# First projection into the turn's banks, second at once, small copies on ScalarE, and squares behind their own chunk

### What does this kernel compute?

```python
zxbcdt = hidden_states @ in_proj_w.T           # gate | x, B, C | dt
xBC = silu(causal_conv(xBC, 4 taps) + bias)    # x: 128 heads of 64; B, C: 8 groups of 128
dt = softplus(dt + dt_bias)
xs, Adt = x * dt, A * dt                       # A = -exp(A_log)
A_cumsum = cumsum(Adt) within a chunk
Y_diag = (C B^T * exp(segment_sum(Adt))) xs    # inside a chunk
states, Y_off = ...                            # carried from chunk to chunk
y = (Y_diag + Y_off + D * x) * silu(gate)
y = y * rsqrt(mean(y * y over a group's 1024 channels) + eps) * norm_w
out = y @ out_proj_w.T
```

### Which lines change?

The first x projection (of B) goes into pw instead of px, so the second one, into px, runs directly behind the first z projection. The first taps of B and C have a function of their own; C's are summed in `y[:, 3, :]`, B's in `u`. ScalarE makes one square of the softplus and the four copies of dt and its sums; the maximum moves ahead of the wait for the exponentials. In each group B's transposes go between the two halves of the z projection. The squares of a chunk are summed behind that chunk's own product, instead of two chunks' behind each even one.

```diff
         pw = ctx.enter_context(nc.psum_tensor("pw", [P, CH, P], F32))
         pw_st = pw[:, 0:BATCH * NST, :].rearrange("p (b c) n -> p b c n", b=BATCH)
         po = pd[:, :, :].rearrange("p (r a) n -> p r (a n)", r=2)
+        px_first = pw[:, :, :].rearrange("p (b c) n -> p b (c n)", b=BATCH)
 
         merge_ps0 = px[:, :, :].rearrange("p b (k n) -> p (b k) n", n=2 * P), pz[:, 0, :]
...
             load_w(2)
             e.wait_ge(wdt_lo_ok, done(1))
             e.wait_ge(wdt_hi_ok, done(1))
-            e.wait_ge(dt_cp, done(3))
+            e.wait_ge(dt_cp, done(2))
             e.dma_start(acum_scr, y[:, 4, :]).then_inc(s_scr, 16)
             e.wait_ge(s_scr, 16)
 
...
                 e.wait_ge(taps, done(3 * m))
                 project(px, wx_hi, wx_lo).then_inc(pe_x, 1)
 
-            def project_z(m, n_z, n_c):
+            def project_z(m, n_z, n_c, before=None):
                 e.wait_ge(wz_hi_ok, done(m + 1))
                 e.wait_ge(wz_lo_ok, done(m + 1))
                 e.wait_ge(z_ok, done(n_z))
                 e.wait_ge(tapsc, done(3 * n_c))
-                project(pz, wz_hi, wz_lo, steps=STEPS[:-1])
+                project(pz, wz_hi, wz_lo, steps=STEPS[:-1], before=before)
 
             def project_z_end():
 
...
 
             project(po, y_hi[:, 0, 0:KH, :], y_lo[:, 0, 0:KH, :], steps=[(b, k) for k in range(KH) for b in range(BATCH)],
                     before=split_wait).then_inc(pe_dt, 1)
-            project_x(0)
+            e.wait_ge(wx_hi_ok, done(1))
+            e.wait_ge(wx_lo_ok, done(1))
+            project(px_first, wx_hi, wx_lo).then_inc(pe_x, 1)
             project_z(0, 0, 0)
             project_z_end()
+            e.wait_ge(wx_hi_ok, done(2))
+            e.wait_ge(wx_lo_ok, done(2))
+            project(px, wx_hi, wx_lo).then_inc(pe_x, 1)
 
             e.wait_ge(s_par, 16 * 7)
             e.wait_ge(sp, done(NSP))
             for c in range(CH):
                 e.transpose(pd[:, c, :], y[:, 7, c * P:(c + 1) * P], ident).then_inc(pe_dtT, 1)
-            for c in range(CH):
-                e.transpose(pw[:, c, :], y[:, 6, c * P:(c + 1) * P], ident).then_inc(pe_dtT, 1)
-
             e.wait_ge(dt_cp, done(1))
             for c in range(CH):
                 mm = e.matmul(pd[:, c, :], xs[:, c, :], triu, start=True, stop=True)
             mm.then_inc(pe_cum, 1)
-            e.wait_ge(dt_cp, done(2))
+            e.wait_ge(taps, done(3))
+            for c in range(CH):
+                e.transpose(pw[:, c, :], y[:, 6, c * P:(c + 1) * P], ident).then_inc(pe_dtT, 1)
+            e.wait_ge(dt_cp, done(3))
             for c in range(CH):
                 mm = e.matmul(pw[:, c, :], triu, xs[:, c, :], start=True, stop=True)
             mm.then_inc(pe_cum, 1)
...
                 e.matmul(pw[:, r * CH // 2, 0:2], ysum[:, r, :], ones,
                          start=True, stop=True).then_inc(pe_var, 1)
 
-            project_x(1)
-
 
             def lora_13(i, ps):
                 e.wait_ge(m_fhi, done(i + 1))
...
             def group(g, last):
                 m0, n0 = g * (TPG + 1), g * TPG
 
-                e.wait_ge(x_ok, done(m0 + 1))
-                e.wait_ge(ms_ok, done(g * CH))
-                e.wait_ge(e2_off, done(n0))
-                e.wait_ge(dt_cp, done(4))
-                for c in range(CH):
-                    mm = e.transpose(pw[:, c, :], xT[:, c * P:(c + 1) * P], ident)
-                mm.then_inc(pe_tb, 1)
-                project_z(m0 + 1, n0, g + 1)
+                def turn_b(b, k):
+                    if (b, k) == (1, 0):
+                        e.wait_ge(x_ok, done(m0 + 1))
+                        e.wait_ge(ms_ok, done(g * CH))
+                        e.wait_ge(e2_off, done(n0))
+                        e.wait_ge(dt_cp, done(4))
+                        for c in range(CH):
+                            mm = e.transpose(pw[:, c, :], xT[:, c * P:(c + 1) * P], ident)
+                        mm.then_inc(pe_tb, 1)
+
+                project_z(m0 + 1, n0, g + 1, turn_b)
                 project_z_end()
                 e.wait_ge(btok_ok, done(g + 1))
                 e.wait_ge(c_ok, done(g + 1))
...
                     out_chunk(g, q, c, c % 2)
                     if c == 0:
                         e.wait_ge(e2_off, done(n + 1))
-                    if c % 2 == 0:
-
                         e.wait_ge(ms_ok, done(q))
-                        squares(q, 0)
-                        squares(q + 1, 1)
+                    if c >= 2:
+                        e.wait_ge(ms_ok, done(q - 1))
+                    squares(q, c % 2)
                     if last and c >= 3:
                         turn_h(c - 3, (0, 1))
 
...
                 e.wait_ge(s_wz, 16 * (m + 1))
                 e.wait_ge(pe_z, done(m))
                 e.activation(wz_hi[:, :, :], wz_raw[:, :, :], ACT.Copy).then_inc(wz_hi_ok, 1)
+
+            def first_taps_alone():
+
+                e.wait_ge(par_ok, done(2))
+                e.wait_ge(pe_x, done(1))
+                e.activation(u[:, :].rearrange("p (b t) -> p b t", b=BATCH), px_first, ACT.Identity,
+                             bias=convx[:, 0:1, TAPS], scale=convx[:, 0:1, TAPS - 1]).then_inc(tap0, 1)
+                e.wait_ge(h_hi_ok, done(KH))
+                e.wait_ge(h_lo_ok, done(KH))
+                e.wait_ge(pe_z, done(1))
+                e.activation(y[:, 3, :].rearrange("p (b t) -> p b t", b=BATCH), pz[:, :, :], ACT.Identity,
+                             bias=convc[:, 0:1, TAPS], scale=convc[:, 0:1, TAPS - 1]).then_inc(tap0c, 1)
 
             def first_tap(m, n_c):
                 e.wait_ge(pe_x, done(m + 1))
...
                     e.wait_ge(pe_out, done(q))
                 e.activation(thx[:, :], u[:, :], ACT.Tanh).then_inc(th_x, 1)
 
-            def tanh_c(g):
+            def tanh_c(g, src):
                 e.wait_ge(tapsc, done(3 * (g + 1)))
                 e.wait_ge(pe_off, done(g * TPG))
-                e.activation(CT[:, :], u[:, :], ACT.Tanh).then_inc(th_c, 1)
+                e.activation(CT[:, :], src, ACT.Tanh).then_inc(th_c, 1)
 
             def tanh_z(m, k, q):
                 e.wait_ge(pe_z, done(m + 1))
...
             e.wait_ge(c_half, done(2))
             e.activation(y[:, 7, :], y[:, 5, :], ACT.Tanh, bias=hv[:, 3:4], scale=-0.5).then_inc(dt_exp, 1)
             split_x(1)
+            e.wait_ge(dt_exp, done(2))
+            e.wait_ge(sp, done(4))
+            e.activation(y[:, 5, :], y[:, 6, :], ACT.Square).then_inc(sp_sq, 1)
+            first_taps_alone()
             split_z(1)
-            e.wait_ge(par_ok, done(2))
-            first_tap(0, 0)
+            e.wait_ge(pe_dtT, done(CH))
+            e.activation(xs[:, :, :], pd[:, :, :], ACT.Copy).then_inc(dt_cp, 1)
+            e.wait_ge(pe_cum, done(1))
+            e.activation(y[:, 4, :].rearrange("p (c n) -> p c n", n=P), pd[:, :, :], ACT.Copy).then_inc(dt_cp, 1)
+            e.wait_ge(pe_dtT, done(2 * CH))
+            e.activation(dt_tok[:, :, :], pw[:, :, :], ACT.Copy).then_inc(dt_cp, 1)
             tanh_x(0)
-            first_tap_c(0)
-            tanh_c(0)
-            first_tap(1, 1)
+            tanh_c(0, y[:, 3, :])
+            e.wait_ge(pe_cum, done(2))
+            e.activation(a_tok[:, :, :], pw[:, :, :], ACT.Copy).then_inc(dt_cp, 1)
+            first_tap(1, 0)
             split_x(2)
             split_z(2)
             tanh_z(1, 0, 0)
...
 
             def taps_x(m, which=(0, 1, 2)):
                 e.wait_ge(tap0, done(m + 1))
-                add_taps(px, lambda i: convx[:, ds(m, 1), i], taps, 3 * m, which)
+                add_taps(u[:, :], px, lambda i: convx[:, ds(m, 1), i], taps, 3 * m, which)
 
             def taps_c(g, which=(0, 1, 2)):
                 e.wait_ge(tap0c, done(g + 1))
-                add_taps(pz, lambda i: convc[:, ds(g, 1), i], tapsc, 3 * g, which)
+                add_taps(u[:, :], pz, lambda i: convc[:, ds(g, 1), i], tapsc, 3 * g, which)
 
             def silu_x(m, n):
                 e.wait_ge(th_x, done(m + 1))
...
                 e.wait_ge(y_diag, done(n))
                 e.scalar_tensor_tensor(xT[:, :], thx[:, :], 1.0, u[:, :], ALU.add, ALU.mult).then_inc(x_ok, 1)
 
-            def silu_c(g):
+            def silu_c(g, src):
                 e.wait_ge(th_c, done(g + 1))
-                e.scalar_tensor_tensor(CT[:, :], CT[:, :], 1.0, u[:, :], ALU.add, ALU.mult).then_inc(c_ok, 1)
+                e.scalar_tensor_tensor(CT[:, :], CT[:, :], 1.0, src, ALU.add, ALU.mult).then_inc(c_ok, 1)
 
             def silu_z(n, k):
                 e.wait_ge(th_z, done(n + 1))
...
             e.wait_ge(pe_dt, done(1))
             step(e.tensor_scalar(v, pd[:, :, :].rearrange("p c n -> p (c n)"), hv[:, 0:1], None, ALU.add))
             step(e.scalar_tensor_tensor(t5, v, -1.0, v, ALU.mult, ALU.min))
+            step(e.tensor_scalar(v, v, 0.0, None, ALU.max))
             e.wait_ge(dt_exp, done(2))
             step(e.scalar_tensor_tensor(t6, t7, 1.0, t6, ALU.add, ALU.mult))
```

(36 more changed lines are left out.)

### What did one profiled run look like?

One profiled execution on the slowest core, in us unless ns is written; L12 is line 12 of the kernel. 1 busy time (PEld: TensorE's weight loads), 2 busy tenths in 40 slices (PEclk: granted clock), 3 DMA queues, 4 the chain that ended last, 5 costly groups with the idle time before them and its releaser, 6 DMA issues.

```text
span 1813.4 us, 33153 instructions
## 1 busy us (share of the span) xinstructions
PE 1762.6 (97%) x10359; PEld 1482.5 (82%) x10359; DVE 1356.4 (75%) x1631; ACT 1127.0 (62%) x2125; POOL 722.7 (40%) x696
## 2 busy tenths in 40 slices
PE   6999999999999999999999999999999999799998
PEld 5788888888888888888888888888888888678877
DVE  6788868886888768886888688867888688764444
ACT  2788638873787458864887388837885488432221
POOL 1366215641556135522653156414661256323310
PEclk8999999999999999999999999999999999899999
DMA  4323103320333023211231122302330233102201
GB/s 143 113 101 106 58 35 110 109 81 7 108 107 112 7 69 121 99 40 52 104 121 58 35 94 108 98 6 87 112 113 17 76 98 107 48 16 80 79 20 41
DMA packets 58055, 140.43 MB, mean 77 GB/s; under 512 B 7120, under 2 KB 18672, under 8 KB 49840
## 3 DMA queue, kind: packets, MB, share of 16 engines
q1 hardware_dynamic: 58032, 140.13, 23.2%
HBM read 137.49 MB, written 2.62 MB: 77 GB/s over the span
## 4 chain that ended last, share of the span: by engine, by line
PE 87%; DVE 7%; issue 4%; ACT 1%; POOL 1%; DMA 0%; DVEq 0%; SPq 0%; POOLq 0%; ACTq 0%
PE pz L434 8%; PE pz L436 8%; PE pz L435 8%; PE px L434 7%; PE px L436 7%; PE px L435 7%; PE pd L511 6%; PE pd L534 6%; PE pd L536 5%; PE pd L535 5%; PE pw L521 5%; PE pw L500 4%; PE pw L491 3%; PE pd L706 1%; PE pd L707 1%
## 5 line engine op out<-in xcount | busy, mean ns | idle before, releaser
L767 ACT ACTIVATE L<-Ab,a_col 128x128 f32<-128x128 f32 x1024 | 307.8, 392 | 12.3 <-POOL a_col L1392 5.8
L984 DVE SCALAR_TENSOR_TENSOR u<-px,convx,u 128x1022 f32<-128x1022 f32 (+2 forms) x216 | 276.3, 1279 | 27.2 <-DVE u L984 10.0
L434 PE MATMUL pz<-hT_hi,wz_hi 128*128 128x512 f32 (+1 forms) x664 | 272.3, 410 | 0.9 <-DVE u L984 0.9
L434 PE MATMUL px<-hT_hi,wx_hi 128*128 128x512 f32 (+1 forms) x664 | 267.6, 403 | 0.9 <-DVE u L984 0.8
L436 PE MATMUL px<-hT_hi,wx_lo 128*128 128x512 f32 (+1 forms) x664 | 260.6, 393 | 0.0
L436 PE MATMUL pz<-hT_hi,wz_lo 128*128 128x512 f32 (+1 forms) x664 | 260.4, 392 | 0.0
L435 PE MATMUL pz<-hT_lo,wz_hi 128*128 128x512 f32 (+1 forms) x664 | 259.8, 391 | 0.0
L435 PE MATMUL px<-hT_lo,wx_hi 128*128 128x512 f32 (+1 forms) x664 | 259.1, 390 | 0.0
L1020 DVE TENSOR_TENSOR L<-L,G 128x1024 f32<-128x1024 f32 x128 | 167.6, 1348 | 90.8 <-ACT L L779 90.8
L534 PE MATMUL pd<-wo_hi,y_hi 128*128 128x512 f32 x512 | 204.8, 400 | 0.0
L295 POOL TENSOR_TENSOR xsd<-xs,w_st 128x384 f32<-128x384 f32 x126 | 102.2, 832 | 252.7 <-DVE xs L1026 252.7
(11 more groups left out here) (168 smaller groups left out, 3621.9 us busy)
## 6 DMA issues: line engine op xcount, KB each, us to landing
Ab<-acum_scr SPq DMA_DIRECT2D x64, 1024.0 KB, 4.7
wx_raw<-in_wpair SPq DMA_DIRECT2D x73, 256.0 KB, 3.0
wz_raw<-in_wpair SPq DMA_DIRECT2D x73, 256.0 KB, 3.1
wo_raw<-in_wo SPq DMA_DIRECT2D x64, 256.0 KB, 2.6
wx_raw<-in_w1T SPq DMA_DIRECT2D x10, 256.0 KB, 2.9
wz_raw<-in_w3T SPq DMA_DIRECT2D x10, 256.0 KB, 2.9
wo_raw<-in_w2T SPq DMA_DIRECT2D x10, 256.0 KB, 3.0
y<-in_hT SPq DMA_DIRECT2D x4, 512.0 KB, 7.0
```

The costliest lines, as they stand in the source:

```text
L434: e.matmul(ps[0:rows, b, :], w_hi[:, k, 0:rows], hT_hi[:, k, t], start=(k == 0), stop=False)
L767: a = e.activation(L[:, h, c, :], Ab[:, h, c * P:(c + 1) * P], ACT.Relu, bias=a_col[:, c, h:h + 1], scale=-1.0)
L984: e.scalar_tensor_tensor(u3[:, :, back:LEN], ps[:, :, 0:LEN - back], w(TAPS - 1 - back), u3[:, :, back:LEN], ALU.mult, ALU.add).then_inc(s ...
```

### What were the times without the change?

| | |
|---|---|
| median of 3 runs | 1810.55 us |
| profiled execution | 1815.24 us, span 1813.4 us |
| mean granted TensorE clock | 0.991 of full speed |
| TensorE busy | 1762.6 us (97%) |
| VectorE busy | 1356.4 us (75%) |
| ScalarE busy | 1127.0 us (62%) |
| GpSimd busy | 722.7 us (40%) |
| chain that ended last | PE 87%, DVE 7%, issue 4%, ACT 1%, POOL 1% |

### Did it help?

New time over old: 0.9904, so faster.

The kernel after takes 1792.86 us (median of 4 runs, 1792.14 to 1793.83), the kernel before 1810.16 us beside it (4 runs, 1809.66 to 1811.08). The ratio is 0.9904, with a 95% interval of 0.9892 to 0.9917: faster by 17.3 us. The prediction was 1793.5 us, range 1788 to 1800.

What follows compares the result with a forecast made beforehand. The prediction took TensorE, busy 97% of the span, to bound the kernel. From 1810.5 us it took 11 for the groups and 7 for the opening and added 1 for the last group: 1793.5 us, range 1788 to 1800.

Steps and rivals of the forecast that it cites:

- The main cause: Out-projection of each group: product 1 no longer waits for chunk 1's squares; 1.4 us a group, 11 us in all.
- The opening: Before the groups: C's taps overlap the copies, second x projection fills the softplus wait; 4.8 to 8.3 us, say 7.
- two reasons: In the opening: second x projection done in TensorE's softplus wait, and C's taps overlapping the copies; together 7 us.
- The clock in the opening: TensorE's eight turns: at 1.94 us second pair's taps start about 52, at 1.04 about 48.5; gain 4.8 to 8.3 us.
- The cost at the tail: Last group: the last chunk's mean square, power and addition to acc follow its product; 1 us lost.
- The feared other side: Odd chunks of eight groups: acc delays the product two chunks on by 1 us; 32 us added, about 1825; slower 0.03.

### Why was the prediction right?

**The main cause: TensorE no longer waits for the squares of chunk 1 behind the out-projection of chunk 0.** TensorE bounds this kernel (97% busy before), so each wait removed from it shows in the time. Before, it stood 11.7 us in eight waits for the sum of squares of the next chunk, whose product it had not even begun. With each chunk's squares behind its own product these waits are gone. From the first product with carried states to the last group, a stretch with seven out-projections, the profiled span is 9.8 us shorter, 1.4 us a group. That stretch took 1464.5 us in the kernel before and 1464.2 with only the opening changed, and 1454.7 to 1455.0 in five traces with each chunk's squares behind its own product and B's transposes between the halves of the z projection, whatever their opening. With the group part of the change alone the kernel took 1801.17 us against 1810.9, 9.7 us of the 17.3, though the move of B's transposes made its opening 1.4 us longer. The prediction said 1.4 us a group, 11 us in all. It came from the right comparison: not how long the wait was, but what TensorE would wait for next. The low part of chunk 1 (y_lo), which its product needs, was ready at 207.23 us when the product of chunk 0 ended near 207.2, so almost nothing of the wait was to come back; one wait of 0.7 us did, in the last group.

**The opening: 7 us predicted, 7.65 us in the profile, 6.8 us in the times.** The opening is counted from the first step of the softplus to the first product with carried states: 60.50 us before, 52.85 after. With the opening alone the kernel took 1804.09 us against 1810.9. The prediction gave two reasons, that the second x projection is done while TensorE waits for the softplus, and that C's taps and the copies overlap. The runs show that they are not two gains to be added but two conditions:

- With the projection put back behind the sums and all else as changed, the kernel took 1799.45 us, 6.7 us more by the ratios; VectorE stood 7.93 us for B's transposes.
- With the projection early, but copies and C's chain in the old order, it took 1802.92 us, 9.8 us more; TensorE stood 7.69 us for C's taps.

Both of these have B's transposes between the halves of the z projection, and the old opening with this move took 61.94 us. The new one takes 9.1 us less; the first of the two keeps 1.9 us of that and the second nothing. Before the change TensorE's path (5.5 us of projection, then transposes of B, then z) and VectorE's path (copies, taps of B, taps of C) were nearly equally long: TensorE waited 0.89 us at their join. Shortening one alone makes it wait for the other. With the copies alone back on VectorE it took 1796.75 us, and the trace puts the second pair's taps 4.5 us later.

**The clock in the opening was the term that the prediction left open.** It gave 4.8 us if the turns stayed at 1.94 us for eight and 8.3 us if they took 1.04. The turns, eight transposes of the softplus' result, took 1.06 us behind a wait of 1.1 us, as the prediction supposed for its shorter time: in all eight traces they took 1.94 us where TensorE had waited 6.7 to 8.7 us ahead of them, and 1.06 or 1.07 where it had waited 0.9 to 1.7. But the first sums behind them took 3.41 us, mostly at the lower clock (2.05 in another run with the same order), and this the prediction didn't foresee.

**A term left out: the softplus itself.** From its first step to its last it took 18.99 us before and 17.35 after, 1.64 us less, and the prediction names no gain for it. 0.7 us is the maximum that now runs while VectorE waits for the exponentials. The other 0.9 us was not foreseen: a step of 0.77 us had taken 1.67 us while GpSimd subtracted, and now that subtraction falls into an idle stretch of VectorE; in the six traces with the new list the step takes 0.69 to 0.87 us. That 7 came out so near is therefore luck in part: it was chosen between 4.8 and 8.3, and a shorter softplus and slower sums, neither of them counted, worked against each other. No run had the shorter softplus as its only change, so its share of the time isn't shown.

**The cost at the tail was over-sized, and what a companion move is for was missed.** 1 us was set against the gain because the last chunk's mean square now follows its product; TensorE's wait for the last acc grew by 0.5 us, from 2.6 to 3.1. Not foreseen was why B's transposes move too. With them put back ahead of the z projection, TensorE waits 1.5 us in six groups for the last chunk's mean square and 1.4 us in the opening for a_tok, one of ScalarE's copies (1795.21 us, 2.3 more; the intervals overlap, but the stretch of seven groups is 2.3 us longer too). In the old opening the move itself costs 1.4 us, because there the transposes had been done during a wait.

**The feared other side did not come.** The slower case supposed that acc, now always behind its own product, would delay the product two chunks on. In group 0 of the kernel after VectorE waits 0.74 us for the power of chunk 0, ends acc at 201.67 us and y_lo of chunk 2 at 202.81, and TensorE needs both for the product of chunk 2 only at 203.36. No wait of TensorE in an out-projection is left in the list but the 0.7 us.

### What carries over to other kernels?

When an engine that bounds the kernel waits, ask what the second-latest of its inputs is: the wait is worth only the distance to that one. Small side products for a later step (here the squares of the next chunk) belong behind the work that they belong to, not bundled ahead of it. Where two engines' paths into a join are almost equally long, shortening either alone yields little (here 0 and 1.9 us of 9.1), so such changes have to be tried together and taken apart one by one to see what each is worth.

### What did the runs show of the hardware?

**The granted TensorE clock in the opening differs from one run to another with the same order of work.** The first sums (16 matmuls of 128x128 behind the first turns) took 3.21 us in the kernel before and 2.02 us with the group part of the change alone, whose opening has the same order up to there and a wait of 8.7 us, against 8.3, ahead of the turns (the eight transposes of the softplus' result). Windows over the sums show the clock (us, PE busy and count, PEclk, DMA share, GB/s); first of the kernel after with B's transposes put back ahead of the z projection, then with only the opening changed:

```profile
36.05:38.10 2.05, 2.05 (x18) 1.00 0.00 0
```

```profile
35.07:38.80 3.73, 3.73 (x17) 0.50 0.00 0
```

1.00 is 2.4 GHz and 0.50 is 1.2 GHz. Both kernels have the same work up to there, with waits of 0.9 and 1.7 us ahead of the turns and of 1.1 us ahead of the sums, and still they stand at different levels. The Trainium skill's page "TensorE: Matmul & The Clock Gate", Part 1: The HAM clock gate, names these two levels as the states of TensorE's clock and says that the moment of the change varies from run to run. The traces agree: one of these two stretches is at 0.50 and the other at 1.00. It is worth 1.2 to 1.7 us in this opening, and is one reason why a difference of 2 us between two single profiles isn't to be read as an effect of the code.

The last group shows it again. From the product at 1542.36 us in the kernel before to the transposes of acc (1616.65) there are 74.3 us; with only the opening changed, and the same order in the groups, 71.5. The granted clock is 0.88 in the first stretch and 0.90 in the second. In the kernel before TensorE stood 2.2 us for a sum of squares at 1568.5 us, and most of the products behind it up to 1575 took 0.63 us each; in the other run it stood 0.6 us there and they took 0.39 or 0.40 us but for the first.

**VectorE and GpSimd slow each other where their instructions overlap.** In the opening of the kernel before, timeline of GpSimd and VectorE:

```profile
23.50 2.25 POOL L1377 TENSOR_TENSOR wx_lo<-wx_raw,wx_hi 128x512 fp32r<-128x512 f32 x1 [7.81 <-ACT wx_hi L722]
...
24.62 1.67 DVE L1142 TENSOR_SCALAR y<-y 128x1024 f32<-128x1024 f32 x1
```

The same step takes 0.77 us in the kernel after, and the subtraction for wx_lo 1.30 us, since it falls into a stretch in which VectorE waits; the one for wz_lo meets a step of the polynomial there, which then takes 2.21 us instead of 1.24 (before the change one such step took 2.18 us). Not every step that overlaps is longer: VectorE's step of 1.23 us at 23.36, under way when the subtraction above started, is not. The Trainium skill's "GPSIMD Engine Reference", section 1, Specifications, says that GpSimd's SBUF interfaces are shared with VectorE; the durations here agree with that.
